# Output projection, first norm, gates and expert lists of batch b-1 placed in the job slots of attention for batch b

## The diff under test

The stage `after_attention` is gone. Its work for batch b-1 is cut into pieces that each have a slot in batch b's attention; every piece on TensorE writes the bank `po` in turn with the value products, in the order of `FULL_STEP`: heads to rows (a), heads to columns (b), output projection (c), x1 to columns (d), gates (g), positions (pos), value products (v). Heads stay in SBUF and are not stored. The output bias is added to the residual rows by GpSimd, in place of matmuls. The scatters of a batch are waited for at the lists of the next. The first batch has no such work before it, and the last batch's follows the loop. The statistics of the next batch's rows move from the second half to the first, and the square root chain serves both norms. The experts' weight buffers take the place of tiles that are used only before the loop's end.

```diff
+FULL_STEP = ("a11", "b1", "c0", "c1", "v00", "a00", "v01", "a01", "d0", "b0", "d1", "g", "pos", "v10", "a10", "v11")
+FIRST_STEP = ("v00", "a00", "v01", "a01", "b0", "v10", "a10", "v11")
+LAST_STEP = ("a11", "b1", "c0", "c1", "d0", "d1", "g", "pos", "count")
+POST_STEPS, FIRST_POST_STEPS = 35, 3
...
+HEADS_AT = 15
+
+LAST_HEADS_AT = 4
+LAST_COLUMNS_AT = 6
+ROWS_AT = (9, 11)
+ROW_STATS_AT = (10, 12)
+STATS_AT = (4, 5, 6, 7)
+MEANS_AT = 8
+ROW_MEANS_AT = 13
+CHAIN_AT = (14, 15, 16, 17)
+SHIFT_AT = 18
+X1_AT = (18, 19)
+
+X1_MORE_AT = (0, 1)
+MORE_HEADS_AT = 1
+X1_COLUMNS_AT = (2, 4)
+COLUMNS_AT = 3
+GATES_AT = 6
+HIGHEST_AT = 7
+DIFFERENCES_AT = 8
+EXPONENTIALS_AT = 9
+BEFORE_AT = 9
+POSITIONS_AT = 10
+RANKS_AT = 10
+SLOTS_AT = 11
+TOTALS_AT = 12
+SHARES_AT = 13
+MASKS_AT = 14
+WEIGHTS_AT = 16
+RANK_SLOTS_AT = 17
+INDICES_AT = 18
...
+            def step(b, half, post, more, one_more):
                 un = 2 * b + half
                 g = PROLOGUE_GEN + GEN * b + half * STEP_GEN[0]
-                if more_x and half == 0:
-                    sp.wait_ge(xh_ready, NT * (b + 2))
-                    load_x(b + 2)
+                if half and post:
+                    store_x1(b - 1)
+                if half and one_more:
+                    load_x(b + 3)
                 if more:
                     store_split(b + 1, half)
 
                     sp.wait_ge(scr_out[half], 32 * (b + 2 + half)).then_inc(sp_wait_apart, 1)
                     sp.wait_ge(st_ready, UJOBS * un + UJOBS // 2)
                     load_rows(b + 1, half, 0)
-                store_o(b, half, 0)
+                if half == 0:
+                    load_residual(b, post)
                 if more or half == 0:
                     load_max(g + (2 if half == 0 else 0) + 2 if more else g, 1 - half)
                 if more:
                     sp.wait_ge(st_ready, UJOBS * (un + 1))
                     load_rows(b + 1, half, 1)
-                store_o(b, half, 1)
 
             for half in range(2):
...
+            def add_bias(b):
+
+                pool.wait_ge(xb_in, 16 * (b + 1)).then_inc(wait_apart, 1)
+                nc.gpsimd.tensor_tensor(xb[:, :, :], xb[:, :, :], bo_s[:, :, :].to_broadcast([P, NT, D]), ALU.add
+                                        ).then_inc(xb_ready, 1)
...
+            def lists(p):
+                pool.wait_ge(idx_ready, p + 1).then_inc(wait_apart, 1)
+                pool.wait_ge(scat, DMA_SCATTERS * p + 16).then_inc(wait_apart, 1)
...
+                pool.sem_inc(picks_taken, 1)
+                for t in range(NT):
+                    for r in range(TOPK):
+                        scatter(t, r, scat)
...
+                if more_x and half == 0:
                     normalise(b + 2, xt)
-
-            with pool.Fori(0, B - 2) as b:
+                if half == 0:
+                    add_bias(b)
+                if half and post:
...
                         project_out(un + 2, half, a, g + (2 if half == 0 else 0) + a)
+                    if post and half == 0:
+                        if n == LAST_COLUMNS_AT:
+                            heads_out(1, po_at(b, post, "b1"))
+                        if n in X1_AT:
+                            x1_out_of(b - 1, X1_AT.index(n))
+                    if post and half:
+                        if n in X1_MORE_AT:
+                            x1_out_of(b - 1, len(X1_AT) + X1_MORE_AT.index(n))
+                        if n in X1_COLUMNS_AT:
+                            h = X1_COLUMNS_AT.index(n)
+                            x1_columns(h, po_at(b, post, f"d{h}"))
+                        if n == GATES_AT:
+                            gates_out(po_at(b, post, "g"))
+                        if n == EXPONENTIALS_AT:
+                            exponentials(b - 1)
+                    if half and n == COLUMNS_AT:
+                        heads_out(0, po_at(b, post, "b0"))
                     if n == PV_AT:
-                        o_from_psum(un, 0)
-                    exps(un, n)
-                o_from_psum(un, 1)
-
...
+            def normal_heads(quarter, k):
+
+                dve.wait_ge(po_ready, k + 1)
+                heads = po[:, :].rearrange("p (t h e) -> p t h e", t=NT, h=4)
+                stepped(nc.vector.reciprocal(rec[:, :, :], heads[:, :, :, DH]))
+                settle()
+                nc.vector.tensor_tensor(
+                    oh[:, :, 4 * DH * quarter:4 * DH * (quarter + 1)].rearrange("p t (h e) -> p t h e", h=4),
+                    heads[:, :, :, 0:DH], wide(rec[:, :, :].rearrange("p t (h a) -> p t h a", a=1), [P, NT, 4, DH]),
+                    ALU.mult).then_inc(po_free, 1)
+
+            def add_rows(p, h, k):
+                if h == 0:
+                    dve.wait_ge(xb_ready, p + 1)
+                dve.wait_ge(po_ready, k + 1)
+                nc.vector.tensor_tensor(res[:, 2 * h:2 * h + 2, :].rearrange("p t n -> p (t n)"), po[:, :],
+                                        xb[:, 2 * h:2 * h + 2, :].rearrange("p t n -> p (t n)"), ALU.add
+                                        ).then_inc(po_free, 1)
...
+                        if post and n == LAST_HEADS_AT:
+                            normal_heads(3, po_at(b, post, "a11"))
+                        if more_x and n in STATS_AT:
+                            if n == STATS_AT[0]:
+                                dve.wait_ge(x_in, 16 * (b + 1)).then_inc(dve_wait_apart, 1)
+                            statistics(STATS_AT.index(n), xt)
+                        if more_x and n == MEANS_AT:
+                            means(b + 2)
+                        if post and n in ROWS_AT:
+                            h = ROWS_AT.index(n)
+                            add_rows(b - 1, h, po_at(b, post, f"c{h}"))
+                        if post and n in ROW_STATS_AT:
+                            h = ROW_STATS_AT.index(n)
+                            row_statistics(h, po_at(b, post, f"c{h}"))
+                        if post and n == ROW_MEANS_AT:
+                            row_means()
+                        if (post or more_x) and n in CHAIN_AT:
+                            chain(CHAIN_AT.index(n), done, first, last)
+                        if post and n == SHIFT_AT:
+                            shifts(done)
+                        if n == HEADS_AT:
+                            normal_heads(0, po_at(b, post, "a00"))
+                    else:
+                        if n == MORE_HEADS_AT:
+                            normal_heads(1, po_at(b, post, "a01"))
+                        if post:
+                            if n == HIGHEST_AT:
+                                highest(po_at(b, post, "g"))
+                            if n == DIFFERENCES_AT:
+                                differences()
+                            if n == BEFORE_AT:
+                                counts_before()
+                            if n == RANKS_AT:
+                                ranks()
+                            if n == TOTALS_AT:
+                                totals(b - 1)
+                            if n == SHARES_AT:
+                                shares()
+                            if n == MASKS_AT:
+                                rank_masks()
+                                rank_shares()
+                            if n == WEIGHTS_AT:
+                                rank_weights()
+                            if n == SLOTS_AT:
+                                slots_of(b - 1, po_at(b, post, "pos"))
+                        if n == HEADS_AT:
+                            normal_heads(2, po_at(b, post, "a10"))
+                        if post and n == RANK_SLOTS_AT:
+                            rank_slots()
+                        if post and n == INDICES_AT:
+                            indices()
+                    if ahead:
                         maxima(un + 1, n)
+                if ahead:
                     neg_out(un + 1, neg)
-                    if more:
-                        v_out(half, neg + 1)
-
-            with dve.Fori(0, B - 2) as b:
+                if more:
+                    v_out(half, neg + 1)
+                if half:
+                    assert at[0] == POST_STEPS, at[0]
+
...
+            def heads_to_rows(q, k):
+
+                pe.wait_ge(po_free, k)
+                for t in range(NT):
+                    ins = nc.tensor.transpose(po[:, t * P:(t + 1) * P], ov[:, q, t * P:(t + 1) * P], idf[:, :])
+                ins.then_inc(po_ready, 1)
+
+            def heads_to_columns(c, k):
+
+                pe.wait_ge(po_free, k)
+                for t in range(NT):
+                    ins = nc.tensor.transpose(po[:, t * P:(t + 1) * P], oh[:, t, c * P:(c + 1) * P], idf[:, :])
+                ins.then_inc(po_ready, 1)
+
+            def mix_heads(h, k):
+
+                pe.wait_ge(po_free, k)
+                for t in range(2):
+                    for c in range(DC):
```

(248 more changed lines are left out.)

784 lines of the change are left out of this document (273 added, 511 removed).

## The program it belongs to

```python
# x: (8, 512, 256), 16 heads of 16, 8 experts of width 1024, top 2
xn = (x - mu) * rsqrt(var + 1e-5) * gamma + beta
q, k, v = xn @ Wq.T + bq, xn @ Wk.T + bk, xn @ Wv.T + bv      # per head
attn = softmax(causal(q @ k.T * scale + interpolated rel_bias))
x = layernorm(x + (attn @ v) @ Wo.T + bo)                      # first norm
gate = x @ W_gate
mask = softmax(gate where gate >= 2nd highest, else -inf)
y_e = relu(x @ W1[e] + b1[e]) @ W2[e] + b2[e]
out = layernorm(x + mean over e of mask_e * y_e)
```

## Baseline

| | |
|---|---|
| median of 3 runs | 1263.98 us (1263.84 to 1264.43) |
| profiled execution | 1251.46 us, span 1249.6 us |
| PE busy | 1012.2 us (81%) |
| DVE busy | 637.6 us (51%) |
| ACT busy | 561.8 us (45%) |
| POOL busy | 472.8 us (38%) |
| HBM read, written | 75.80 MB, 49.09 MB |

### Its profile

How to read it: one execution, slowest core, us unless ns; L and a number is a source line. 1 busy time by engine, 2 the same in 40 slices (tenths; PEclk the granted TensorE clock), 3 DMA queues, 4 the chain that set the end, 5 groups by cost and what they waited for, 6 DMA issues and landing times. The chain is left out here.

```text
span 1249.6 us, 24441 instructions
## 1 busy us (share of the span) xinstructions
PE 1012.2 (81%) x7557; PEld 839.2 (67%) x7557; DVE 637.6 (51%) x1604; ACT 561.8 (45%) x1084; POOL 472.8 (38%) x632
## 2 busy tenths in 40 slices
PE   6669999999999998867740079998998999999940
PEld 1336666666666664756630069998998999999940
DVE  5456766667666662566642133444444454344414
ACT  2205555455555565212210045555565565555515
POOL 4221312213122110034435465555554555556533
PEclk9959999999999999888765579998999999999985
DMA  6275456564555560477480152334344232222236
GB/s 139 56 143 128 120 133 140 129 136 118 135 134 124 122 160 36 148 128 178 91 213 1 43 144 41 65 88 99 54 106 106 42 73 46 45 41 44 43 71 229
DMA packets 82094, 127.85 MB, mean 102 GB/s; under 512 B 11200, under 2 KB 56768, under 8 KB 78848
## 3 DMA queue, kind: packets, MB, share of 16 engines
q1 hardware_dynamic: 52224, 94.17, 29.9%
q0 software_dynamic: 17216, 20.53, 10.3%
q10 hardware_dynamic: 12608, 12.58, 4.2%
HBM read 75.80 MB, written 49.09 MB: 100 GB/s over the span
## 5 line engine op out<-in xcount | busy, mean ns | idle before, releaser
L393 ACT ACTIVATE probs<-st 128x512 f32<-128x512 f32 x320 | 186.0, 600 | 89.8 <-PE st L617 70.0
L475 DVE TENSOR_REDUCE mx<-sm 128x1 f32<-128x512 f32 (+2 forms) x384 | 182.2, 508 | 72.1 <-PE sm L604 68.8
L1401 PE MATMUL py<-w_hi,hT_hi 128*128 128x256 f32 x592 | 172.6, 292 | 20.2 <-issue 16.8
L1452 ACT ACTIVATE hT<-ph,b_s 128x256 f32<-128x256 f32 x296 | 124.9, 476 | 141.3 <-PE ph L1387 141.3
L1387 PE MATMUL ph<-xT_hi,w_hi 128*128 128x256 f32 x592 | 169.5, 286 | 1.0 <-DVE xT_lo L1499 1.0
L1401 PE MATMUL py<-w_lo,hT_hi 128*128 128x256 f32 x592 | 169.2, 286 | 0.0
L1387 PE MATMUL ph<-xT_lo,w_hi 128*128 128x256 f32 x592 | 169.0, 285 | 0.0
L1401 PE MATMUL py<-w_hi,hT_lo 128*128 128x256 f32 x592 | 168.7, 285 | 0.0
L1387 PE MATMUL ph<-xT_hi,w_lo 128*128 128x256 f32 x592 | 168.5, 285 | 0.0
L1520 DVE TENSOR_TENSOR hT_lo<-hT,hT_hi 128x512 fp32r<-128x512 f32 x148 | 101.4, 688 | 124.0 <-ACT hT_hi L1455 123.6
L604 PE MATMUL sm<-ks,qs 112*128 112x512 f32 (+3 forms) x512 | 159.8, 375 | 0.0
(11 more groups left out here) (186 smaller groups left out, 1846.6 us busy)
## 6 DMA issues: line engine op xcount, KB each, us to landing
scratch_qk<-qsp SPq DMA_DIRECT2D x32, 512.0 KB, 2.8
w_s<-in_w SPq DMA_DIRECT2D x16, 1024.0 KB, 5.5
qs<-scratch_qk SPq DMA_DIRECT2D x32, 256.0 KB, 3.8
ks<-scratch_qk SPq DMA_DIRECT2D x32, 256.0 KB, 5.7
scratch_o<-ov SPq DMA_DIRECT2D x32, 256.0 KB, 5.3
ov<-scratch_o SPq DMA_DIRECT2D x8, 1024.0 KB, 8.3
xt<-in_x SPq DMA_DIRECT2D x15, 512.0 KB, 5.7
qs<-scratch_qk SPq DMA_DIRECT2D x32, 128.0 KB, 4.5
```

The lines of the kernel that those rows point to most:

```text
L393: nc.scalar.activation(probs[:, q, JOBS * (pair % 2) + j, :], st[n % ST_BANKS][:, :], ACT.Exp).then_inc(st_free, 1)
L475: ins = nc.vector.tensor_reduce(mx[:, 2 * pair + a, t:t + 1], bank[:, at:at + cols], AX.X, ALU.max)
L1401: ins = nc.tensor.matmul(py[h][:, 0:D], lhs[:, f, cols], rhs[e % 2][:, f, :], start=(f == 0 and n == 0), stop=(f == FC - 1 and n == 2))
L1452: nc.scalar.activation(hT[:, f, :], ph[i][:, f % 2, :], ACT.Relu, bias=b1_s[:, e, f:f + 1], scale=1.0).then_inc(h_ready, 1)
```

## A guess before measuring

TensorE was taken to set the pace in attention, and a chain of waits the stage behind it, with no engine full. 1264 less 159 saved plus 88 added gave 1193 us, likeliest 1187, range 1152 to 1218.

## Measured

The edit saved 3.8% of the run time.

The changed kernel took 1212.18 us (1209.13 to 1215.63) beside 1264.2 us of the kernel before, a ratio of 0.962 with the 95% interval 0.9578 to 0.9662: 52 us faster. The kernel before took 1249.7 to 1255.3 us in three later comparisons, and its profiled execution 1251.46 us; the changed kernel's took 1215.63 us.

A forecast was written before the change was run, and what follows sets the result against it.

The forecast's parts named there:

- 229 us of stage saved: Between attention's end near 495 us and the first expert transpose at 724.22 us: the whole stage goes, 229 us.
- 70 us of tail given back: After the loop: the last batch's work comes back as a tail of about 70 us, leaving 159 us saved.
- 88 us more in attention: In attention: moved TensorE work, 78 us, plus stalls on VectorE's steps, 10 us in all.
- where 20 were put down: In the tail: one batch's work from the shift to the index columns, estimated at 20 us.
- Forecast 11.5 us per batch: On TensorE in attention: transposes 7.8 us, output projection 4.0, gates and positions 0.3; some 11.5 us on about 50.
- the step that added 1 to 2 us of stalls per batch: In attention: VectorE's in-order steps share two score banks and one value bank with TensorE; 10 us of stalls in all.
- half a price: In the last batch's attention: half of a full batch's price for the moved TensorE work.
- the final step from 1193 to 1187: On the whole sum: modelled matmul times include some waiting, so the likeliest case was put at 1187 us, not 1193.
- The rival that GpSimd's splits of the queries and keys, late behind its lists, would stall attention: In attention: late splits behind 13 us of scatters cost 10 us or more per batch, about 1270 us; chance of slower 0.04.

The follow-up runs named there:

- a second comparison: The changed kernel, unchanged, run again beside the kernel before on the same chip: 1212.10 us beside 1255.29, ratio 0.9671.

## Looking back

### Why the prediction was right in kind, and which term it had too small

The forecast was 1187 us in a range of 1152 to 1218, from 229 us of stage saved, 70 us of tail given back and 88 us more in attention. Measured: 1212.2 us, 52 us faster, and 43 us in a second comparison; by the traces 163.9 us of the stage went and attention took 129.9 us more.

- **The main cause, and right: the stage behind attention was a chain that left every engine part idle, and hiding it under attention removed 163.9 us.** From the end of attention to the first expert transpose it took 229.6 us before and 65.7 us after, for the last batch alone. The forecast for that tail, 70 us, was 4 us too long: from the shift of the row norm to the index columns it took 14 us where 20 were put down. That the stage was more than a wait for scatters is shown by a run of the old kernel with two buffers for the list tiles: without any wait for landings it was 22 us faster (1233.0 beside 1255.3 us), half of the whole change's 43 us, and 207 us of the stage still stood, with the lists waiting for the indices.
- **Right: the moved matmuls cost their full time, since TensorE is full in attention.** Forecast 11.5 us per batch for the transposes, the projection, the gates and the positions; a batch that kept the full clock has TensorE busy 60.24 us, 10.2 more than the 50.01 before. With the output projection issued twice the span grew by 30.7 us (27.0 of it in attention), where 4 us for each batch would be 32, and no wait grew shorter for it.
- **Too small: the step that added 1 to 2 us of stalls per batch, 10 us in all, for the shared banks.** The time in which TensorE is not busy rose from 2.5 to 7.0 us per batch: the wait for VectorE's count of earlier picks (9.7 us in five batches), for the maxima (7.7 from 1.6) and for the last exponentials (3.1). No single slot makes them; VectorE, on which TensorE waits, is nearly full there (busy 3.83 of 4 us in the first row below). With the positions' matmuls and their reader a slot later the wait split into 6.1 and 3.7 us, and with the counts and the positions two slots later it was 10.3 us; both kernels took the changed kernel's time (ratios 0.964 and 0.967 to the kernel before).
- **Missing in the sum: the granted clock.** Attention ran at 1.00 before; after, four of five batches had stretches at 0.50, which is 1.2 GHz. The batch that had none took 67.25 us, its neighbour with the same records 70.30: 3.05 us; over five batches the loss is 2.7 us on average (349.50 less five times 67.25). What went before was a stretch in which VectorE kept TensorE waiting, as here in the changed kernel, first at the count of earlier picks and then at the end of a first half:

```profile
200.00:204.00 4.00, 2.07 (x18) 1.45 (x16) 3.83 (x11) 1.67 (x5) 1.87 (x2) 1.00 0.24 92
204.00:208.00 4.00, 4.00 (x26) 1.35 (x28) 2.36 (x12) 1.04 (x2) 0.00 (x0) 0.57 0.57 154
208.00:212.00 4.00, 3.99 (x45) 2.95 (x38) 2.30 (x7) 2.41 (x5) 0.00 (x0) 1.00 0.67 88
...
176.00:180.00 4.00, 2.17 (x14) 1.33 (x13) 3.39 (x12) 1.92 (x4) 2.60 (x3) 1.00 0.01 4
180.00:184.00 4.00, 3.73 (x28) 1.34 (x32) 0.05 (x1) 0.14 (x1) 4.00 (x3) 0.57 0.68 133
```

  In the first of these TensorE was busy 2.07 of 4 us, then the clock fell, with the value product in that stretch, and came back. Of the eight drops in the five batches three come behind the wait for the counts, three behind the waits for the maxima and the last exponentials at the end of a first half, and two behind that for the maxima at the end of a second. Moving the positions, or the counts, could cure at most the first kind. Shortening VectorE's square root by six small operations per batch, in the kernel with the positions a slot later, left no drop at the end of a first half, kept the clock at 1.00 in three batches of five where one had it, and gave 9.3 us (1198.5 for 1207.8). The Trainium skill (TensorE: Matmul & The Clock Gate, "HAM oscillation — how this bites in real kernels") tells of a loop whose waits for loads throttle the clock in each round; this trace agrees as to the effect, with waits for VectorE, but not in each round: the batch from 312.60 us had them too, at the same places and of the same lengths, and kept 1.00. Why one such wait is followed by a drop and another is not, no run here shows.
- **The sum, put right from the traces**, in us of attention: start 2.9, first batch 6.7, five full batches 86.8 (17.4 each, about 10.2 of matmuls, 4.5 of waits and 2.7 of clock), the seventh 19.3, the last 14.2. That is 129.9 where 88 was forecast; 42 us of error, of which the tail gave 4 back. The last batch alone cost 14 us where half a price, 6, was put down: there the clock was low as well, 0.82 on average from 587.06 us on.
- **Wrong in sign: the final step from 1193 to 1187**, which took 6 us off because the rows' matmul times include some waiting. The moved matmuls did come cheaper than put down, 10.2 us of busy time per batch for 11.5, but waits and clock took 7.2 us per batch where 1 to 2 were allowed, so the sum had to go up.
- **The rival that GpSimd's splits of the queries and keys, late behind its lists, would stall attention** did not come: the lists of 13 us sit there, but TensorE waited for no DMA and not for GpSimd in the five batches.
- **The base.** The forecast subtracted from 1264 us what its rows showed in an execution of 1251 us. By the two profiled executions the gain is 36 us, so part of the 52 us is the spread of the kernel before between comparisons, 1250 to 1264 us. That 1212 us lies in the range is in part luck: from 1251 us the same sum and last step give 1174 us, 38 us under what was measured, and a gain of 77 us stood against 36 to 52.

### What to carry to other kernels

Work moved from an idle stage into one whose bounding engine is full was paid there at its full price on that engine, plus a share for the waits and the clock: here 17.4 us per batch for 10.2 us of matmuls. Price it by three terms: busy time, new waits of the bounding engine, and the clock behind those waits; count the stretches in which it runs half empty, not only the longest wait. Before moving a stage, ask what a cheaper step inside it gives: a second buffer for the lists alone gave 22 of the 43 us.

### What the hardware showed that I had not expected

- A VectorE addition of 128x8 bf16 took 161 ns at the median, and up to 1211 ns where GpSimd's subtraction of 128x512 ran. The four additions and GpSimd's operation of one batch in the changed kernel:

```profile
200.54 1.82 DVE L832 TENSOR_TENSOR before<-before,picked_b 128x8 bf16<-128x8 bf16 x4
200.88 1.26 POOL L460 TENSOR_TENSOR early<-early 128x512 fp32r<-128x512 f32 x1 [0.18 <-POOL early L458]
```

  With the order changed, the same subtraction held three f32 additions instead (1.47 us for 0.64). The Trainium skill (SBUF — State Buffer, "SBUF: two separate sides") says that VectorE's operations with two SBUF inputs and GpSimd's that read SBUF take one port pair in turn, each for the whole instruction; both traces agree.
- The scatters' landing is long beside their issue: in the tail of the changed kernel the last of eight was issued at 665.78 us and took 0.97 us, and the next stage, which waits for the landing, started at 675.75 us, 9 us later. The time varies: in the kernel before the seven waits for a batch's scatters, 61.4 us in all, lasted from 3.2 to 16.3 us.

```profile
565.29 0.21 POOL L882 CAST pay<-tokf 128x32 int32<-128x32 f32 x1 [16.31 <-DMA slots<-pay,idx]
...
671.52 0.21 POOL L882 CAST pay<-tokf 128x32 int32<-128x32 f32 x1 [3.22 <-DMA slots<-pay,idx]
```
